# Adjacency product in two steps on one core: v turned by VectorE and spread by ScalarE, wide sums of nine panels left in PSUM, narrow and wide step as one run

## The chip, the cores and the metric

The kernel runs on one core of one Trainium2 chip. The metric is device microseconds of one execution; three timed runs of the kernel before gave 395.97 to 396.31 us, with a median of 396.29 us.

## The reference, cut to what matters

```python
h = jnp.maximum(_layernorm(x, axis=-1), 0.0)                                  # 5120 x 64
u = par_u[0] * par_u[1] * (diag_u[:, None] * h[:2048] @ W_u) + h[:2048]
i = par_i[0] * par_i[1] * (diag_i[:, None] * h[2048:] @ W_i) + h[2048:]
e = jnp.concatenate([u, i], axis=0)
g = adj @ (adj.T @ e)                                                         # adj is 5120 x 5120, f32
out = x + (g - mean(g)) * rsqrt(var(g) + 1e-05) * ln_gamma + ln_beta + h
```

Nearly all the work is in the two products with adj, in fp32. adj is 105 MB and is read from HBM once.

## The kernel before, in words

adj is walked in ten panels of 512 columns. A panel lies in `work[:, p % 2]` as 40 tiles of 128 rows, and comes in ten loads of 1 MB (four tiles each, semaphores `adj_in`), issued by SP. Two panels fit, so the loads of panel p + 2 wait until the second product has read panel p (`step_done`).

For each panel two products are formed. The first is v = adj.T @ e for the panel's columns: `add_pairs` (L522) adds the 40 tiles, two at a time ("a pair", of which there are twenty), into one half of a PSUM bank, `v_sum[p % 2]`, 64 output rows for the left and 64 for the right half of the columns. Each fp32 matmul shows as two issued instructions in the profile, so a pair is eight of them. As soon as a pair has been added, VectorE transposes its two tiles in place in 32 x 32 blocks (`turn`, L390), which makes them fit for the second product.

The second product, h += adj[:, panel] @ v, then runs on the turned tiles with four row groups of 32 partitions, each with its own PSUM bank `h_sum[g]`. It needs v in blocks, a block of 32 rows by 64 in each row group: ScalarE copies v out of PSUM (`take_v`, L318), TensorE transposes it (`flip_v`, L530), and ScalarE writes it four times, shifted by a row group each time, into `v_rep` (L326 to L332). The second product is cut in a wide step (32 tiles, 512 columns a matmul, L551) and a narrow step (8 tiles, 256 columns, L578), since a bank holds only 16 tiles of each half. After each, VectorE adds the four banks to the sums in SBUF, `h_acc` (`take_h`, L400 and L403).

The order on TensorE is written out by hand. For panel p it is: four pairs of panel p (`WIDE_AT`), the wide step of panel p - 1, the other sixteen pairs of p, the narrow step of p - 1, and `flip_v(p)`. Panel 1 has no pairs ahead of the wide step. For the last panel the wide step is cut in two half steps of 16 tiles (L565), so that the layer norm of the first tiles (`center_group`, L622) can begin early; then comes the last narrow step, and the final norm of its tiles (L647).

Ahead of the panels, five chunks of x are normed, turned by TensorE (`flip_rows`, L499), read by ScalarE (`take_turned`, L296), multiplied with W_u or W_i (`multiply`, L510), and scaled and added into `e`. These links stand in each engine's queue in a fixed order, mixed with the pairs and turns of panel 0.

Of the kernel before, what the change touches and what calls it, by code (L numbers as in the profile page):

```python
# [10 lines left out]
P = 128  # L11
# [10 lines left out]
def build(nc, x, adj, W_u, diag_u, par_u, W_i, diag_i, par_i, ln_gamma, ln_beta, out):  # L22
# [9 lines left out]
    JB = W // P  # L32
# [7 lines left out]
    WIDE_AT = 4  # L40
    TAKE_AT = 16
    LAST_STEP = 2 * (PANELS - 1)

    with ExitStack() as ctx:
# [16 lines left out]
        v_rep = sb("v_rep", [P, G, JB, D])  # L61
        v_t = sb("v_t", [P, W // 2])
# [20 lines left out]
        turned = v_rep[:].rearrange("p s j d -> p (s j d)").rearrange("p (b k r) -> p b k r", b=2, k=4)  # L83
# [5 lines left out]
        v_flip = bank("v_flip")  # L89
        spare = bank("spare")  # L90

        flip_bank = [h_sum[0], h_sum[1], v_sum[1], v_flip, spare]
        late = [v_sum[0], v_sum[1], v_flip, spare]
        fin_bank = [h_sum[0], h_sum[1], late[0], late[1]]
# [3 lines left out]
        w_in = sem("w_in")  # L98
# [9 lines left out]
        norm_in = sem("norm_in")  # L108
        adj_in = [[sem(f"adj_in{b}_{k}") for k in range(GROUPS)] for b in range(2)]
# [22 lines left out]
        v_taken = sem("v_taken")  # L132
        v_flipped = sem("v_flipped")
        v_ready = sem("v_ready")
        step_done = sem("step_done")
# [38 lines left out]

        def group_rows(t, m):
            return t[:, 0:2 * WIDE, :].rearrange("p (b h m k) d -> p b m k h d", b=2, h=2, m=2)[:, m // 2, m % 2]
# [7 lines left out]
        def _(sp):  # L184
            def load_x(c):
                sp.dma_start(xr[:, chunk(c), :], tiles_of(x_users, x_items, CHUNK * c, CHUNK)).then_inc(x_in[c], 16)

            def load(p, k):
# [6 lines left out]
            for p in range(PANELS):  # L195
# [78 lines left out]
        def _(act):  # L274
            act.wait_ge(cleared, 1)
            act.dma_start(w_two[0:D, 0, 0:D], W_u).then_inc(w_in, 16)
            act.dma_start(diag[:, 0:TU], diag_u.rearrange("(p t) -> p t", t=TU)).then_inc(diag_in, 16)
            act.dma_start(diag[:, TU:T], diag_i.rearrange("(p t) -> p t", t=TI)).then_inc(diag_in, 16)
            act.dma_start(w_two[0:D, 1, 0:D], W_i).then_inc(w_in, 16)
# [24 lines left out]
            act.wait_ge(w_in, 2 * 16)  # L304
            nc.scalar.copy(w_two[D:P, :, D:P], w_two[0:D, :, 0:D]).then_inc(w_copied, 1)  # L305
            for c in range(CHUNKS):
                take_turned(c)
                if c + 1 < CHUNKS:
                    square(c + 1)
                if c == 0:  # L310
                    act.wait_ge(par_spread, 1)
                    nc.scalar.copy(par[:].rearrange("p k n -> p (k n)"), spare[:, 0:4]).then_inc(par_ready, 1)
                root(c)
                clip(c)

            def take_v(p):
                act.wait_ge(pair_added, PAIRS * (p + 1))
                nc.scalar.copy(v_t[:], v_sum[p % 2][:, 0:W // 2]).then_inc(v_taken, 1)  # L318

            def moved(rows, s):  # L320
                return v_rep[rows, s].rearrange("q (h k) d -> q h k d", h=2)

            def repeat_v(p):
                act.wait_ge(v_flipped, p + 1)
                blocks = v_flip[:, 0:JB * D].rearrange("q (k h d) -> q h k d", h=2, d=D)
                nc.scalar.copy(moved(slice(0, P), 0), blocks).then_inc(v_ready, 1)  # L326
                nc.scalar.copy(moved(slice(P // 2, P), 2), blocks[0:P // 2])
                nc.scalar.copy(moved(slice(0, P // 2), 2), blocks[P // 2:P]).then_inc(v_ready, 1)  # L328
                for s in (1, 3):
                    for q in range(G):  # L330
                        g = (q + s) % G
                        last = nc.scalar.copy(moved(slice(SQ * g, SQ * g + SQ), s), blocks[SQ * q:SQ * q + SQ])  # L332
                    last.then_inc(v_ready, 1)

            for p in range(PANELS):
                take_v(p)
# [21 lines left out]
            fin_root(TAIL)  # L358

        @block.vector  # L360
        def _(dve):
# [30 lines left out]
            def take_h(p, narrow):  # L392
                step = 2 * p + narrow
# [277 lines left out]
```

## Time and profile before

| What | Value |
|---|---|
| timed runs | 395.97, 396.29, 396.31 us |
| profiled execution, its own time | 397.91 us |
| its span (first to last instruction) | 396.1 us |
| mean granted TensorE clock | 0.993 of full |
| TensorE busy | 376.5 us (95%) |
| VectorE busy | 288.6 us (73%) |
| ScalarE busy | 59.5 us (15%) |
| GpSimd busy | 39.7 us (10%) |
| adj loads | 100 of 1 MB; 272 GB/s over the span, 380 to 393 while they run |

The span is what the profiler saw between the first and the last instruction; the execution's own time also has what lies around that. Matmuls overlap in the array, so their starts, not their busy time, tell how fast they follow each other; the chain of waits gives each stage the time from its release to the next stage's.

### The profile page before, as it was taken

The numbers are of one execution on the slowest core, as the hardware profiler recorded it, in microseconds if no ns is written. First come the engines' busy times: TensorE is split into PE (matmuls) and PEld (weight loads), VectorE is DVE, ScalarE is ACT, GpSimd is POOL, SyncE is SP. The second block draws the span as 40 slices with busy tenths as digits, with TensorE's granted clock in tenths as the row PEclk, the third lists the DMA queues.
The fourth block names the chain that finished last, engine by engine and source line by source line (L and its number), as shares of the span: only waits on it lengthen the run. The fifth ranks groups of instructions, "written<-read, shape, count | busy, mean of one in ns | idle before, by whom it ended". The sixth has DMA issues, their size and how long they took to land.

```text
span 396.1 us, 12418 instructions
## 1 busy us (share of the span) xinstructions
PE 376.5 (95%) x5826; PEld 222.4 (56%) x5826; DVE 288.6 (73%) x333; ACT 59.5 (15%) x155; POOL 39.7 (10%) x50
## 2 busy tenths in 40 slices
PE   3999699999999999999999999999999999998992
PEld 2766236644664565366446646644664575466881
DVE  4869719992986598298849848892985698298555
ACT  3430400040030004002200400030040004003211
POOL 4635900000000000000000000000000000000055
PEclk9999899999999999999999999999999999999998
DMA  8999999990997499399939957992996599200012
GB/s 258 390 386 382 386 387 387 387 362 18 389 386 285 167 387 386 127 328 386 349 104 390 387 188 265 387 387 60 393 387 253 201 388 387 92 2 2 5 56 79
DMA packets 55443, 108.39 MB, mean 274 GB/s; under 512 B 2368, under 2 KB 3392, under 8 KB 55392
## 3 DMA queue, kind: packets, MB, share of 16 engines
q1 hardware_dynamic: 54816, 107.49, 74.4%
q8 instruction: 45, 0.74, 0.8%
q10 hardware_dynamic: 448, 0.05, 0.1%
q0 software_dynamic: 128, 0.07, 0.1%
q14 instruction: 6, 0.05, 0.0%
HBM read 106.29 MB, written 1.31 MB: 272 GB/s over the span
## 4 chain that ended last, share of the span: by engine, by line
PE 91%; DVE 5%; DMA 1%; ACT 1%; ACTq 0%; issue 0%; POOL 0%; DVEq 0%; POOLq 0%
PE v_sum L522 42%; PE h_sum L551 32%; PE h_sum L578 9%; DVE work L390 3%; PE h_sum L510 2%; PE h_sum L565 2%; PE v_sum L565 2%; DMA w_two<-L_gnn_W_i_dram 1%; PE v_flip L530 1%; PE v_sum L622 1%; PE h_sum L622 1%; DVE fin L453 0%; DVE h_acc L449 0%; ACT v_rep L296 0%; PE v_flip L647 0%
## 5 line engine op out<-in xcount | busy, mean ns | idle before, releaser
L390 DVE STREAM_TRANSPOSE work<-work 128x1024 f32<-128x1024 f32 x200 | 227.5, 1205 | 0.0
L522 PE MATMUL v_sum<-work,e 128*64 128x256 f32 x1600 | 178.4, 382 | 0.0
L522 PEld LDWEIGHTS v_sum<-work,e 128*64 128x64 f32 x1600 | 113.4, 137 | 64.4 <-issue 10.0
L551 PE MATMUL h_sum<-work,v_rep 32*64 32x512 f32 x2304 | 127.3, 594 | 3.0 <-DVE work L390 3.0
L551 PEld LDWEIGHTS h_sum<-work,v_rep 32*64 32x64 f32 x2304 | 50.2, 133 | 75.5 <-issue 72.3
L403 DVE TENSOR_TENSOR h_acc<-h_sum,h_acc 128x512 f32<-128x512 f32 (+1 forms) x64 | 31.2, 550 | 72.1 <-PE h_sum L551 59.5
L318 ACT COPY v_t<-v_sum 128x256 f32<-128x256 f32 x10 | 3.7, 372 | 262.4 <-PE v_sum L522 262.4
L269 POOL TENSOR_TENSOR work<-work,gamma 128x512 f32<-128x512 f32 x4 | 5.1, 1274 | 332.4 <-DVE work L463 332.4
L578 PE MATMUL h_sum<-work,v_rep 32*64 32x256 f32 x1280 | 37.3, 377 | 0.0
L578 PEld LDWEIGHTS h_sum<-work,v_rep 32*64 32x64 f32 x1280 | 28.6, 131 | 7.6 <-issue 3.5
L332 ACT COPY v_rep<-v_flip 32x256 f32<-32x256 f32 x80 | 29.1, 364 | 1.2
L400 DVE COPY h_acc<-h_sum 128x512 f32<-128x512 f32 (+1 forms) x8 | 3.9, 550 | 11.6 <-PE h_sum L551 11.1
L510 PE MATMUL h_sum<-w_two,v_rep 128*128 128x128 f32 x40 | 8.1, 375 | 2.1 <-ACT v_rep L296 2.1
L510 PEld LDWEIGHTS h_sum<-w_two,v_rep 128*128 128x128 f32 x40 | 7.2, 273 | 3.4 <-ACT w_two L305 1.5
L326 ACT COPY v_rep<-v_flip 128x256 f32<-128x256 f32 x10 | 3.7, 372 | 33.2 <-PE v_flip L530 33.2
L565 PE MATMUL h_sum<-work,v_rep 32*64 32x256 f32 x256 | 7.2, 376 | 1.2 <-ACT v_rep L328 1.2
L453 DVE TENSOR_REDUCE fin<-work 128x8 f32<-128x512 f32 x5 | 3.4, 687 | 6.1 <-ACT work L341 4.3
L499 PE MATMUL h_sum<-ident,h_acc 128*128 128x128 f32 x8 | 2.2, 431 | 5.5 <-DVE h_acc L366 5.3
L565 PE MATMUL v_flip<-work,v_rep 32*64 32x256 f32 x64 | 7.4, 376 | 0.0
L565 PE MATMUL spare<-work,v_rep 32*64 32x256 f32 x64 | 7.4, 377 | 0.0
L565 PE MATMUL v_sum<-work,v_rep 32*64 32x256 f32 x128 | 7.3, 376 | 0.0
L565 PEld LDWEIGHTS h_sum<-work,v_rep 32*64 32x64 f32 x256 | 6.0, 131 | 2.2 <-DVE h_acc L403 1.4
(84 smaller groups left out, 124.6 us busy)
## 6 DMA issues: line engine op xcount, KB each, us to landing
work<-adj_dram SPq DMA_DIRECT2D x100, 1024.0 KB, 13.3
xr<-x_dram SPq DMA_DIRECT2D x5, 256.0 KB, 4.8
out_dram<-xr SPq DMA_DIRECT2D x8, 128.0 KB, 1.8
out_dram<-xr SPq DMA_DIRECT2D x1, 256.0 KB, 2.0
gamma<-L_gnn_ln_gamma_dram POOLq DMA_DIRECT2D x1, 32.0 KB, 5.0
beta<-L_gnn_ln_beta_dram POOLq DMA_DIRECT2D x1, 32.0 KB, 5.1
w_two<-L_gnn_W_u_dram ACTq DMA_DIRECT2D x1, 16.0 KB, 3.4
par_row<-L_gnn_par_u_dram POOLq DMA_DIRECT2D x1, 0.0 KB, 3.9
```

The source lines that it names most:

```text
L269: nc.gpsimd.tensor_tensor(z, z, over_tiles(gamma[:], 8), ALU.mult).then_inc(fin_gamma, 1)
L332: last = nc.scalar.copy(moved(slice(SQ * g, SQ * g + SQ), s), blocks[SQ * q:SQ * q + SQ])
L390: nc.vector.transpose(pair, pair).then_inc(pair_turned, 1)
L400: nc.vector.tensor_copy(rows, sums).then_inc(h_taken, 1)
L403: nc.vector.tensor_tensor(rows, sums, rows, ALU.add).then_inc(h_taken, 1)
L510: last = nc.tensor.matmul(h_sum[2 + c % 2][:, P * k:P * k + P], turned[:, c % 2, k, :], w_two[:, kind, :], start=True, stop=True)
L522: last = nc.tensor.matmul(v_sum[p % 2][D * h:D * h + D, 0:W // 2], e[:, t, :], work[:, p % 2, t, W // 2 * h:W // 2 * h + W // 2], start=t ...
L530: last = nc.tensor.transpose(v_flip[:, P * k:P * k + P], v_t[:, P * k:P * k + P], ident[:])
L551: last = nc.tensor.matmul(h_sum[g][D * h:D * h + D, 0:WIDE * SQ].rearrange("d (b t r) -> d b t r", b=2, r=SQ), v_rep[SQ * g:SQ * g + SQ, s ...
L565: last = nc.tensor.matmul(banks[g][D * h:D * h + D, 0:HALF * SQ].rearrange("d (t r) -> d t r", r=SQ), v_rep[SQ * g:SQ * g + SQ, SHIFTS[n], ...
L578: last = nc.tensor.matmul(h_sum[g][D * h:D * h + D, 0:NARROW * SQ].rearrange("d (t r) -> d t r", r=SQ), v_rep[SQ * g:SQ * g + SQ, SHIFTS[n ...
L622: last = nc.tensor.matmul(fin_bank[m][:, P * k:P * k + P], h_acc[:, 4 * m + k].rearrange("p g r -> p (g r)"), center[:], start=True, stop= ...
```

## The change

- v is turned by VectorE. `turn_v` adds the two parts of v (below), and transposes them in 32 x 32 blocks into `v_t`; TensorE's `flip_v` and its bank are gone.
- v is spread by ScalarE. `repeat_v` writes all 16 blocks of v to all four row groups, in 16 copies of 32 x 256. The first eight (`v_ready` 2p + 1) free the first eight blocks, the next eight the others. `v_rep` is now double, one for each panel parity. In the last panel four of the first eight copies are VectorE's.
- The wide sums stay in `h_sum` for the panels 0 to 8 (`start` only at p = 0), and are copied out once, by `take_wide`, after the wide step of panel 8.
- The narrow sums go to the upper halves of `v_sum[0]` and `v_sum[1]` and to two spare banks, and are added to `h_acc` by `take_narrow` as before.
- Narrow and wide step of panel p - 1 stand together, between nine pairs of panel p and the other eleven (`WIDE_AT` 9). As the narrow sums share the banks of v, v is added in two parts: ScalarE keeps the first part (`keep_v`), the second goes to the other half of the bank. For panel 1 the cut is after two pairs, and the wide step comes before the narrow one; in the last panel the narrow step 8 comes after the pairs.
- Loads wait for `wide_done` and `narrow_done` in place of `step_done`. Panel 0 comes in twenty loads of 512 KB, each with its semaphore.
- At the start W_u and W_i have a semaphore each, `multiply(0)` waits for W_u alone, and some links change place. At the end the sums and the norm of the last eight tiles are done in two halves.

```diff
-    WIDE_AT = 4
+    WIDE_AT = 9
+    FIRST_AT = 2
+        v_rep = sb("v_rep", [P, 2, BLOCKS, D])
+        v_t = sb("v_t", [P, BLOCKS // 2, SQ])
+        v_first = sb("v_first", [P, W // 2])
...
+        def rest_sums(p, g):
+            if p == PANELS - 2:
+                return h_sum[g][:, 0:NARROW * SQ]
+            return v_sum[g][:, W // 2:W] if g < 2 else spare[g - 2][:, 0:NARROW * SQ]
...
+            for u in range(PAIRS):
+                load_first(u)
+            for p in range(1, PANELS):
                 for k in range(GROUPS):
                     if p >= 2:
-                        sp.wait_ge(step_done, 2 * (p - 2) + (1 if k < 2 * WIDE // LOAD else 2))
+                        sp.wait_ge(wide_done if k < 2 * WIDE // LOAD else narrow_done, p - 1)
                     load(p, k)
...
+            def keep_v(p):
+                act.wait_ge(pair_added, PAIRS * p + (WIDE_AT if p > 1 else FIRST_AT))
+                if 1 < p < PANELS - 1:
+                    act.wait_ge(narrow_done, p)
+                act.wait_ge(v_turned, p)
+                nc.scalar.copy(v_first[:], v_sum[p % 2][:, 0:W // 2]).then_inc(v_kept, 1)
             def repeat_v(p):
-                act.wait_ge(v_flipped, p + 1)
...
+                act.wait_ge(v_turned, p + 1)
+                at_least(act, wide_done, p - 1)
+                at_least(act, narrow_done, p - 1)
+                for h in range(2):
+                    for g in range(G // 2 if p == PANELS - 1 and h == 0 else G):
+                        for half_d in range(2):
+                            rows, blocks = v_part(p, h, half_d, g)
+                            last = nc.scalar.copy(rows, blocks)
                     last.then_inc(v_ready, 1)
...
+            def turn_v(p):
+                dve.wait_ge(pair_added, PAIRS * (p + 1))
+                at_least(dve, v_ready, 2 * p)
+                rows = v_t[:].rearrange("p j c -> p (j c)")
+                if p == 0:
+                    nc.vector.transpose(rows, v_sum[0][:, 0:W // 2]).then_inc(v_turned, 1)
+                else:
+                    dve.wait_ge(v_kept, p)
+                    nc.vector.tensor_tensor(rows, v_sum[p % 2][:, W // 2:W], v_first[:], ALU.add).then_inc(v_added, 1)
+                    dve.wait_ge(v_added, p)
+                    nc.vector.transpose(rows, rows).then_inc(v_turned, 1)
+            def take_wide():
+                dve.wait_ge(wide_done, PANELS - 1)
                 for g in range(G):
+                    nc.vector.tensor_copy(h_acc[:, 0:WIDE, g, :], h_sum[g][:].rearrange("p (t r) -> p t r", r=SQ)
+                                          ).then_inc(h_taken, 1)
...
-            turn(0, 4, PAIRS)
+            turn(0, 4, TAKE_AT)
+            turn_v(0)
+            turn(0, TAKE_AT, PAIRS)
...
+            for p in range(1, PANELS - 1):
+                ahead = WIDE_AT if p > 1 else FIRST_AT
+                turn(p, 0, ahead)
+                take_narrow(p - 1)
+                turn(p, ahead, TAKE_AT)
+                turn_v(p)
                 turn(p, TAKE_AT, PAIRS)
...
+            def add_pairs(p, first, end, split):
                 if first == 0:
-                    at_least(pe, v_taken, p - 1)
+                    at_least(pe, v_turned, p - 1)
+                    at_least(pe, h_taken, G * (p - 1))
+                if first == split:
+                    pe.wait_ge(v_kept, p)
+                    pe.wait_ge(h_taken, 1 if p == 1 else G * p)
...
-            for p in range(1, PANELS):
-                ahead = WIDE_AT if p > 1 else 0
-                add_pairs(p, 0, ahead)
-                wide_step(p - 1)
-                add_pairs(p, ahead, PAIRS)
-                pe.wait_ge(h_taken, G * (2 * p - 1))
-                pe.wait_ge(pair_turned, PAIRS * p)
-                narrow_step(p - 1, range(G)).then_inc(step_done, 1)
-                flip_v(p)
+            last_p = PANELS - 1
+            add_pairs(1, 0, FIRST_AT, FIRST_AT)
+            wide_step(0)
+            pe.wait_ge(v_kept, 1)
+            narrow_step(0)
+            add_pairs(1, FIRST_AT, PAIRS, FIRST_AT)
+            for p in range(2, PANELS):
+                add_pairs(p, 0, WIDE_AT, WIDE_AT)
+                if p < last_p:
+                    narrow_step(p - 1)
+                wide_step(p - 1)
+                add_pairs(p, WIDE_AT, PAIRS, WIDE_AT)
+            pe.wait_ge(h_taken, SUMS - G)
+            narrow_step(last_p - 1)
```

How the change moves TensorE's stages, one panel in the middle of the program. Before, from the four pairs ahead of a wide step to the flip (`v_sum<-work,e` are the pairs, 512 columns the wide step, `v_flip` the flip):

```order
L522 MATMUL v_sum<-work,e 64x256 x16
L551 MATMUL h_sum<-work,v_rep 64x512 x128
L522 MATMUL v_sum<-work,e 64x256 x64
L578 MATMUL h_sum<-work,v_rep 64x256 x64
L530 MATMUL v_flip<-ident,v_t 128x128 x2
```

With the change, from the last rows of a narrow step to the first of the next (L670, whose rows go in turn to `v_sum` and `spare`):

```order
L670 MATMUL spare<-work,v_rep 64x256 x4
L656 MATMUL h_sum<-work,v_rep 64x512 x128
L633 MATMUL v_sum<-work,e 64x256 x80
L670 MATMUL v_sum<-work,v_rep 64x256 x4
L670 MATMUL spare<-work,v_rep 64x256 x4
```

The flip is gone, wide follows narrow without a stage between, and the eighty matmuls are eleven pairs of one panel and nine of the next.

TensorE's waits at the seam, before (from the flip to the wide step; `adj_in1_0` is the first load of a panel with odd number):

```order
L530 MATMUL v_flip<-ident,v_t 128x128 [waits v_taken]
L530 MATMUL v_flip<-ident,v_t 128x128
L522 MATMUL v_sum<-work,e 64x256 [waits adj_in1_0,v_taken]
L522 MATMUL v_sum<-work,e 64x256 x7
L522 MATMUL v_sum<-work,e 64x256 [waits adj_in1_1]
L522 MATMUL v_sum<-work,e 64x256 x7
L551 MATMUL h_sum<-work,v_rep 64x512 [waits v_ready,pair_turned,h_taken]
```

With the change, from the fourth load of an odd panel to the narrow step:

```order
L633 MATMUL v_sum<-work,e 64x256 [waits adj_in1_3]
L633 MATMUL v_sum<-work,e 64x256 x7
L633 MATMUL v_sum<-work,e 64x256 [waits adj_in1_4]
L633 MATMUL v_sum<-work,e 64x256 x3
L670 MATMUL v_sum<-work,v_rep 64x256 [waits v_ready,pair_turned]
```

Two loads were wanted ahead of the second product of the panel before; now five are.

VectorE in the last panel, with the change (`work<-work` are the turns, L448 is `take_wide`, L515 its share of the spread):

```order
L430 STREAM_TRANSPOSE work<-work 128x1024 [waits pair_added] x13
L448 COPY h_acc<-h_sum 128x16x32 [waits wide_done]
L448 COPY h_acc<-h_sum 128x16x32 x3
L430 STREAM_TRANSPOSE work<-work 128x1024 [waits pair_added] x7
L440 TENSOR_TENSOR v_t<-v_sum,v_first 128x256 [waits v_kept,v_ready,pair_added]
L442 STREAM_TRANSPOSE v_t<-v_t 128x256 [waits v_added]
L515 COPY v_rep<-v_t 32x8x32 [waits v_turned]
```

The first pair behind the last wide step waits on TensorE for `h_taken` 36, a count that these four copies complete.

## Rows read from the trace of the kernel before

**Rows 1.** Page, busy us (share of the span) and instructions of TensorE.

```profile
PE 376.5 (95%) x5826; PEld 222.4 (56%) x5826; DVE 288.6 (73%) x333; ACT 59.5 (15%) x155; POOL 39.7 (10%) x50
```

**Rows 2.** Chain of waits up to the first wide step: start us, us, what.

```profile
2.85 5.41 DMA w_two<-L_gnn_W_i_dram
...
29.22 13.55 DVE work L390 x12
...
42.82 15.38 PE h_sum L551 x256
```

**Rows 3.** Chain of waits, one panel (seven alike follow).

```profile
79.63 3.60 PE v_sum L522 x32
83.23 13.92 PE h_sum L551 x256
97.15 13.96 PE v_sum L522 x128
111.11 3.64 PE h_sum L578 x128
114.75 0.37 PE v_flip L530 x2
```

**Rows 4.** Chain of waits, last flip and first half step.

```profile
363.22 0.38 PE v_flip L530 x2
...
364.80 7.17 PE h_sum L565 x256
```

**Rows 5.** Windows: us, busy us by engine, granted clock, DMA share, GB/s.

```profile
42.25:42.50 0.25, 0.00 (x0) 0.00 (x0) 0.25 (x1) 0.25 (x1) 0.25 (x1) 0.57 1.06 393
43.00:45.50 2.50, 2.50 (x32) 0.76 (x38) 2.50 (x3) 1.02 (x3) 2.42 (x3) 0.50 1.05 388
...
393.00:394.00 1.00, 0.00 (x0) 0.00 (x0) 0.67 (x1) 0.00 (x0) 0.00 (x0) 0.93 0.75 251
```

**Rows 6.** Timeline: start us, us, engine line op, count, idle before and its releaser.

```profile
7.47 0.43 PE L589 MATMUL spare<-par_row,h_acc 128*128 128x4 f32 x2
...
28.35 10.58 PE L522 MATMUL v_sum<-work,e 128*64 128x256 f32 x96
...
41.05 3.00 ACT L332 COPY v_rep<-v_flip 32x256 f32<-32x256 f32 x8
...
79.37 1.42 DVE L400 COPY h_acc<-h_sum 128x256 f32<-128x256 f32 x4 [0.44 <-PE h_sum L578]
...
97.26 2.48 DVE L403 TENSOR_TENSOR h_acc<-h_sum,h_acc 128x512 f32<-128x512 f32 x4 [7.44 <-PE h_sum L551]
...
389.38 1.06 PE L647 MATMUL spare<-center_fold,h_acc 128*128 128x128 f32 x8
```

**Rows 7.** Groups by shape: VectorE's 128x256 additions from PSUM, busy us, mean ns.

```profile
L403 DVE TENSOR_TENSOR h_acc<-h_sum,h_acc 128x256 f32<-128x256 f32 x32 | 11.3, 416 | 12.6 <-PE h_sum L578 12.6
```

**Rows 8.** Loads of L189 in four stretches: count, issue ns, first and last start; landing after issue.

```profile
L189 SPq DMA_DIRECT2D work<-adj_dram x1: 3446/3446/3446, 23.8 to 23.8; - x1
...
DMA to landing us min/median/max: 15.7/15.7/15.7
...
L189 SPq DMA_DIRECT2D work<-adj_dram x5: 368/508/2094, 97.2 to 99.6; - x5
...
DMA to landing us min/median/max: 5.1/10.8/14.8
...
L189 SPq DMA_DIRECT2D work<-adj_dram x5: 368/557/2058, 274.7 to 277.1; - x5
...
DMA to landing us min/median/max: 5.1/9.4/13.5
...
L189 SPq DMA_DIRECT2D work<-adj_dram x5: 367/507/2093, 310.2 to 312.6; - x5
...
DMA to landing us min/median/max: 5.2/9.7/14.9
```

More of the change, by code:

```diff
@@ L88, in build @@
         h_sum = [bank(f"h_sum{g}") for g in range(G)]
[L89 to L94, printed above, removed]
+        spare = [bank(f"spare{b}") for b in range(2)]
+        flip_bank = [h_sum[0], h_sum[1], v_sum[1], spare[0], spare[1]]
+        early = [v_sum[0], v_sum[1], spare[0], spare[1]]
+        late = h_sum
+        fin_bank = [early[0], early[1], late[0], late[1]]
         last_bank = [late[2], late[3]]
         x_in = [sem(f"x_in{c}") for c in range(CHUNKS)]
-        w_in = sem("w_in")
+        w_u_in = sem("w_u_in")
+        w_i_in = sem("w_i_in")
         par_in = sem("par_in")
@@ L108, in build @@
         norm_in = sem("norm_in")
+        first_in = [sem(f"first_in{u}") for u in range(PAIRS)]
         adj_in = [[sem(f"adj_in{b}_{k}") for k in range(GROUPS)] for b in range(2)]
@@ L323, in repeat_v @@
-            def repeat_v(p):
-                act.wait_ge(v_flipped, p + 1)
[L325 to L332, printed above, removed]
+                if c == 0:
+                    act.wait_ge(w_i_in, 16)
+                    nc.scalar.copy(w_two[D:P, 1, D:P], w_two[0:D, 1, 0:D]).then_inc(w_copied, 1)
@@ L416, in _ @@
             inverse(0)
+            var(1)
             take_product(0)
-            var(1)
             center_rows(3)
@@ L449, in take_part, with take_last @@
                     nc.vector.tensor_tensor(rows, sums, rows, ALU.add).then_inc(h_taken, 1)
+            def take_last(half):
+                dve.wait_ge(last_done, 3)
+                for g in range(G):
+                    rows = h_acc[:, WIDE + NARROW // 2 * half:WIDE + NARROW // 2 * half + NARROW // 2, g, :]
+                    sums = early[g][:, NARROW // 2 * SQ * half:NARROW // 2 * SQ * half + NARROW // 2 * SQ]
+                    nc.vector.tensor_tensor(rows, sums.rearrange("p (t r) -> p t r", r=SQ), rows,
+                                            ALU.add).then_inc(h_taken, 1)
             def fin_sum(m, squares):
@@ new lines, in wide_step, with narrow_step @@
+                last.then_inc(wide_done, 1)
+            def narrow_step(p):
+                pe.wait_ge(pair_turned, PAIRS * p + PAIRS)
+                pe.wait_ge(v_ready, 2 * p + 2)
+                for k in range(BLOCKS // 2):
+                    for g in range(G):
+                        for h in range(2):
+                            j = BLOCKS // 2 * h + k
+                            last = nc.tensor.matmul(
+                                rest_sums(p, g)[D * h:D * h + D].rearrange("d (t r) -> d t r", r=SQ),
+                                block_of(p, g, j), rows_of(p, 2 * WIDE, NARROW, g, j),
+                                start=k == 0, stop=k == BLOCKS // 2 - 1)
+                last.then_inc(narrow_done, 1)
@@ new lines, in half_step @@
+            def half_step(b, banks, blocks):
+                for j in blocks:
+                    if b == 0 and j % (BLOCKS // 2) == 0:
+                        pe.wait_ge(v_ready, 2 * last_p + j // (BLOCKS // 2) + 1)
+                    for g in range(G):
+                        for h in range(2):
+                            last = nc.tensor.matmul(
+                                banks[g][D * h:D * h + D, 0:HALF * SQ].rearrange("d (t r) -> d t r", r=SQ),
+                                block_of(last_p, g, j), rows_of(last_p, WIDE * b + HALF * h, HALF, g, j),
+                                start=j == 0, stop=j == BLOCKS - 1)
+                return last
@@ new lines, in rest_step @@
+            def rest_step(banks, blocks):
+                for k in blocks:
+                    for g in range(G):
+                        for h in range(2):
+                            j = BLOCKS // 2 * h + k
+                            last = nc.tensor.matmul(
+                                banks[g][D * h:D * h + D, 0:NARROW * SQ].rearrange("d (t r) -> d t r", r=SQ),
+                                block_of(last_p, g, j), rows_of(last_p, 2 * WIDE, NARROW, g, j),
+                                start=k == 0, stop=k == BLOCKS // 2 - 1)
```

221 lines of the change are left out of this document (111 added, 110 removed).

## The prediction

> **What bounds the kernel now.** I read the page first, then the chain of waits, then the clock by stretches, the timeline at the places that the diff touches, and last the landings of the loads. The page shows TensorE busy for 376.5 us, 95% of the span of 396.1 [rows 1]. The chain of waits says that this is real: from 42.82 us to the end of the last panel's sums it never leaves TensorE, stage after stage [rows 2, 3]. One panel costs 35.49 us there: 3.60 + 13.92 + 13.96 + 3.64 + 0.37 [rows 3], for four pairs, wide step, sixteen pairs, narrow step, flip. The chain leaves TensorE at two ends. Before 42.82 it runs through the weight's load (8.26 us) and, from 29.22, through VectorE's twelve turns [rows 2]. After the last flip at 363.22 the second product starts only at 364.80, behind three copies by ScalarE [rows 4]. So a gain must come out of TensorE's own stages, or out of these ends.
>
> The granted clock is at its full level (2.4 GHz) as long as there is work, but for 42.25 to about 45.7 us, where it is 1.2 GHz [rows 5]. TensorE had done nothing but the short first flip between the end of its pairs at 38.93 [rows 6] and 42.82. The first wide step therefore took 15.38 us where a later one takes 13.92: 1.46 us.
>
> All below is reckoned against the profiled span of 396.1 us. That execution took 397.91 us outside; the timed runs lie at 395.97 to 396.31. I add the difference to their median, 396.29. About 0.2%, 0.8 us, is what a measurement of this kernel can tell from none.
>
> **The change part by part.**
>
> *A, the start.* The first product no longer waits for W_i at 8.26 us: it can follow TensorE's small product of 7.47 to 7.90 [rows 6], 1.4 us earlier than 9.34, and the second flip and the parameters' copy move ahead as well. I followed the chunks link by link with the old durations: turn 4 of panel 0 starts at about 26.1 instead of 29.2. The sure part is 1.4 us, and 3.3 the most I find; I take 3.1, since VectorE's waits in the old chain are for just these links. Then turn 15 ends at 39.7. But now v is turned by VectorE behind it (0.28 us, a quarter of a big turn, of which twelve take 13.55 [rows 2], to 0.42, an operation of this size that reads PSUM [rows 7]; I take 0.4), and eight copies stand before the first block that may be used (3.0 us [rows 6]), where one stood. The wide step starts at 43.1 instead of 42.82: +0.3. Two pairs of panel 1 are done in the gap (-1.8, half of the 3.60 for four [rows 3]). Their load lands at 39.5 [rows 8], so they split the gap into one of some 1.7 us and one of some 1.8 us, and I expect the clock to stay: -1.5. Sum -2.9, with the clock's part -1.5 to 0 and the turns' part from +1.7 worse to 0.2 better.
>
> *B, panel 1.* After narrow step 0 the next pairs wait for VectorE's first copy: 0.11 us from a stage's end to VectorE's start, as at 97.15 to 97.26, then 0.42, and the way back: +0.6 [rows 3, 6, 7]. From that stage end VectorE owes four copies (0.11 + 1.42 [rows 6]) and fourteen turns (15.8) before it can add and turn v (0.9), and ScalarE sixteen copies of 0.375 behind that: 24.3 us. TensorE arrives after 0.6 + 27 pairs of 0.87 = 24.1: +0.2. Sum +0.8 (0.6 to 1.6).
>
> *C, the stages.* Eight flips of 0.37 leave the chain: -3.0 (nothing less: they stood between stages without overlap). Sixteen pairs (128 issues) at 13.96 and four (32) at 3.60 give 0.108 us for an issue and 0.13 for the start of a run [rows 3]; the change has eight runs of pairs fewer, since the second part of a panel and the first of the next are now one: -1.0. Narrow and wide become one run, too. By the half step's 7.17 for 256 issues [rows 4] and the narrow step's 3.64 for 128, an issue is 0.0276 and a start 0.11. I take 0.12 for each of eight joins: -1.0 (0 to -1.3). The sums of nine panels left in PSUM take 32 of VectorE's 128x512 additions away; worth nothing, as VectorE has room once a panel is 35 us. Sum -5.0 (-4.0 to -5.3).
>
> What a start is made of, no row tells. The Trainium skill, "TensorEngine Tiling (Array Packing)", Key Properties, says that changing the tiling mode drains the engine and changing only the tile does not. By that rule the narrow and the wide step, both 32 rows by 64 columns, share one start in full, and the sum stays as it is; were a start the price of new banks instead, the joins would give nothing and the time would be 1.0 us longer.
>
> *D, the tail.* Flip 9 and the copies behind it (363.22 to 364.80) go under narrow step 8, whose 3.64 us cover VectorE's turn (0.9), and the spread shared by two engines (1.5): -1.6. The last sums and roots in halves shorten the end a little: -0.5 (0 to -0.9). Sum -2.1.
>
> *E, a new wait.* In the last panel the pairs after the wide step ask for 36 taken sums, and the last four are VectorE's copies of the wide sums, which can start only when that step is done. Four operations of that size took 2.48 us and began 0.11 behind their stage [rows 3, 6]: TensorE stands 2.6 us. Nothing covers it. +2.6 (2.5 to 2.7).
>
> *F, the loads.* This is the term that decides. SP issues the loads of panel p + 1 when the wide step of p - 1 is done. Before, sixteen pairs, narrow step and flip lay between that and the first of these pairs: 18.0 us [rows 3]. Now only eleven pairs lie there, and pair 8 of the new panel, the first of the fifth load, is due 19 pairs after the wide step: 19 x 8 x 0.108 = 16.4 us, or 16.3 from SP's first issue, which comes 0.1 later. The fifth load lands 2.4 + 14.8 = 17.2 us after the first issue in the first burst shown, 15.9 in the earliest and 17.3 in the latest of seven [rows 8]. That is 0.9, 0 and 1.0 us late, 0.63 in the mean: 4.4 for seven panels (3 to 9), and a new start of the run (0.13) in about five of them: +4.9. Bounds: 0 and 7 x 1.1 = 7.9. I take the mean, as the bursts are the same in size, queue and trigger. A panel then costs about 35.5 us, as before. v is added and turned by 10.6 us after the wide step and ScalarE's sixteen copies (6.0) end at 16.6, while narrow asks for them at 17.3 at the earliest, so they cost nothing.
>
> Sum: -2.9 + 0.8 - 5.0 - 2.1 + 2.6 + 4.9 = -1.7, so 394.6 us.
>
> **The rivals.**
> *The loads are in time* (F is 0): 389.7 us. For it: the earliest burst. Against it: the other two are late by almost a microsecond. 0.12.
> *The start does not move* (slower): if turn 15 still ends near 42.8, the eight copies end at 46.2; the gap in which TensorE has two pairs only grows to 5 us and brings the slow clock back: +3.1 + 1.5, 399.2 us. It decides from where turn 15 ends later than about 41.3: 396.2 without the clock, 397.7 with it. For it: the take of products waits on TensorE in three places of the chain. Against it: W_i's landing heads that chain. 0.13.
> *The clock falls once*, in the start's gaps or in E: 396.1 us. It fell 3.4 us after the last dense product at 38.93, and at the end of the program 3.5 us after TensorE's last at 390.44 [rows 5, 6]; E's 2.6 us are shorter, but not by much. 0.15.
> *Every fifth load is as late as the latest*: +3.0, 397.6 us. 0.10.
> That the change does not do what it says I leave out: the new order shows the joined runs.
>
> **How the numbers follow.** The likeliest case has 0.44, its own range 393.4 to 395.9, and 0.36 of it faster by over 0.8 us. With the loads in time 0.12 and a few of the mixed cases 0.04: faster 0.52. The clock's case is mostly within 0.2%, with 0.08 of the main case and part of the start's: same 0.25. The start and the late loads: slower 0.23. The range runs from 390.8, leaving out most of the first rival, to 397.9, leaving out the worst of the start.
>
> **What would show it.** In the new profile: the first wide step near 43 us at full clock and 13.9 long (A); a TensorE wait on adj loads of 0.3 to 1.1 us ahead of pair 8 of panels 3 to 9 (F), a panel of 35.4 to 35.7 us, no flip in the chain; a 2.6 us wait for VectorE's copies near 348 us (E); half steps right behind narrow step 8 (D). I am wrong if a panel takes 34.8 us (F), if the wide step starts after 45 (A), or if the clock shows another dip.

## The result: slower than before, and the profile after

The changed kernel takes 405.52 us, the median of four runs (404.61 to 406.59); the kernel before, beside it, 396.30. The ratio is 1.0228, with a 95% interval of 1.0193 to 1.0262. I had forecast 394.6 us, and at most 397.9. The profiled execution took 404.61 us with a span of 402.8, where my sum gave a span of 394.4: 8.4 us are to be explained.

First the page after, its rows of TensorE's busy time, of the granted clock, and of the shares of the chain that ended last.

```profile
PE 373.5 (93%) x5806; PEld 230.4 (57%) x5806; DVE 278.9 (69%) x330; ACT 82.5 (20%) x202; POOL 39.6 (10%) x50
...
PEclk9999999999999999999999999999999999999999
...
PE 58%; DMA 23%; DVE 12%; SPq 3%; issue 3%; ACT 0%; DVEq 0%
```

TensorE is busy for 3 us less than before [rows 1], in a span that is 6.7 us longer. The clock shows no dip in this execution. The chain, 91% TensorE before, now runs through the loads for 23% of the span, and for 3% through "issue", which is time in which an engine waited for nothing that the profile shows.

Now the chain of waits after: start in us, length in us, what.

```profile
24.61 13.54 DVE work L430 x12
...
41.97 13.99 PE h_sum L656 x256
...
89.20 0.86 PE h_sum L656 x16
90.06 1.75 issue
91.81 13.21 PE h_sum L656 x240
105.04 0.37 SPq L219
...
107.81 14.27 DMA work<-adj_dram
122.12 1.08 PE v_sum L633 x8
...
126.84 13.84 PE h_sum L656 x256
...
199.44 2.55 PE h_sum L656 x42
202.00 0.52 issue
202.52 12.27 PE h_sum L656 x214
...
237.09 0.83 PE h_sum L656 x8
237.93 0.73 issue
238.66 13.96 PE h_sum L656 x248
252.62 17.42 PE v_sum L633 x160
...
287.56 0.37 SPq L219
...
356.18 2.69 issue
358.87 9.72 PE v_sum L633 x88
368.59 3.64 PE h_sum L670 x128
372.23 0.19 PE v_sum L683 x4
```

Five things stand in these rows.

- The start went as argued, and better: turn 4 of panel 0 at 24.61 where it was at 29.22 [rows 2], the first wide step at 41.97 and 13.99 long, at full clock.
- One panel (from 252.62 to 287.56) has no disturbance at all. It takes 34.94 us where a panel took 35.49 [rows 3]: 20 pairs in 17.42, no flip, narrow and wide step in 17.5.
- In six others pair 8 waits for its load; in the first of them SP issues at 105.04, the fifth load lands at 122.08, 17.04 us later, then 1.08 for the pair. These are F's waits.
- Inside wide steps TensorE stops, after 16 issues at 90.06, after 42 at 202.00, after 8 at 237.93, and the rows name no cause. Nothing of this kind stood in the trace of before, and I had no term for it.
- The wait for the copies of the wide sums is there, 2.69 us at 356.18 (E), and the half steps follow narrow step 8 without a flip, at 372.23 (D).

The list of waits counts TensorE's stops: line, what it waited for, us in total, times, longest.

```profile
PE v_sum L633 <- DMA work<-adj_dram: 7.7, 12, 1.6
PE v_sum L633 <- issue: 3.3, 2, 2.7
PE h_sum L656 <- issue: 3.0, 3, 1.8
```

The three stops of the last row are counted from the end of the matmul before; from issue to issue they are 2.34, 1.11 and 1.32 us, and smaller delays come on top. From a wide step's first issue to the first issue of the run behind it, panels 1 to 7 took 15.91, 13.96, 14.64, 15.45, 15.66, 13.90 and 14.33 us, where an undisturbed one takes 13.88. The excess is 6.7 us. That is the largest part of what I missed, and the experiments had first to say what it is.

**What comes in those stops.** The page has 45 packets on an instruction queue, 0.74 MB, some 16 KB each, before as after. From the packet at 105.2 us to the seventeenth behind it, at 252.1, TensorE issued 2172 matmuls, about 128 a packet: this is TensorE's own program, about 128 matmuls and as many weight loads at a time ("a block" below). First the row of the page, then two windows of the DMA queues (packets, MB, share of 16 engines), 72.75 to 89.25 us and 89.25 to 89.50:

```profile
q8 instruction: 45, 0.74, 0.8%
...
q1 hardware_dynamic: 3062, 6.07, 99.8%
q8 instruction: 1, 0.02, 0.4%
...
q1 hardware_dynamic: 15, 0.03, 29.9%
q8 instruction: 1, 0.02, 27.4%
```

In 16.5 us with the engines full of adj packets but for the last two, one packet of instructions went through, at 72.89. The next starts at 89.28, when the burst ends, and takes 1.10 us (27.4% of 16 engines in 0.25 us). TensorE, stopped since 90.06, goes on at 91.81, 1.4 us after it landed. At 202.52 and 238.66, too, the next issue comes 1.4 and 1.5 us behind a landing. So the theory: **instructions come late**. Counting 127 matmuls to a block, I estimate from the packets' starts that a packet starts 0.2 to 1.6 us behind the end of a block while no loads run, and mostly 2.0 to 3.7 us behind it while they do (a few, behind a stop, later still). With 1.1 and 1.4 that makes up to about 6 us. TensorE uses a block up in 13.7 us of pairs or 6.9 of wide step, but in 3.5 of narrow step.

The Trainium skill, "Runtime: NRT & Kernel Launch", section "Instruction fetch mechanics", says that an engine's instructions are refilled in blocks of 16 KiB, 256 instructions, and that crossing a block is mostly hidden. The size agrees with the packets here. That it is hidden held in the trace of before, where no wide step stops (all but the first take 13.92 us), and does not hold in these rows.

### The profile page after: what moved, and what is told of

The parts are those of the page before. It is cut to its first block, busy times and chain, and to the rows that moved or that the text cites. A ratio compares the mean times of both kernels' runs of the same rounds, so it can differ in the third digit from the quotient of the medians.

```text
span 402.8 us, 12461 instructions
## 1 busy us (share of the span) xinstructions
PE 373.5 (93%) x5806; PEld 230.4 (57%) x5806; DVE 278.9 (69%) x330; ACT 82.5 (20%) x202; POOL 39.6 (10%) x50
## 4 chain that ended last, share of the span: by engine, by line
PE 58%; DMA 23%; DVE 12%; SPq 3%; issue 3%; ACT 0%; DVEq 0%
PE h_sum L656 32%; DMA work<-adj_dram 22%; PE v_sum L633 10%; DVE work L430 10%; PE v_sum L670 6%; SPq L219 3%; PE h_sum L683 2%; PE h_sum L613 2%; PE v_sum L683 1%; PE spare L670 1%; PE h_sum L670 1%; DMA xr<-x_dram 1%; PE h_sum L739 0%; PE v_sum L739 0%; PE v_sum L694 0%
## 5 line engine op out<-in xcount | busy, mean ns | idle before, releaser
L633 PE MATMUL v_sum<-work,e 128*64 128x256 f32 x1600 | 179.2, 381 | 11.1 <-DMA work<-adj_dram 7.7
L368 ACT COPY v_rep<-v_t 32x256 f32<-32x256 f32 x156 | 62.8, 402 | 251.9 <-DVE v_t L442 233.7
L656 PEld LDWEIGHTS h_sum<-work,v_rep 32*64 32x64 f32 x2304 | 57.2, 132 | 70.8 <-issue 69.0
L670 PE MATMUL v_sum<-work,v_rep 32*64 32x256 f32 x512 | 29.7, 377 | 1.1 <-DVE work L430 1.1
L670 PE MATMUL spare<-work,v_rep 32*64 32x256 f32 x512 | 30.0, 377 | 0.2 <-issue 0.2
L670 PEld LDWEIGHTS v_sum<-work,v_rep 32*64 32x64 f32 x512 | 19.9, 132 | 6.4 <-DVE work L430 2.7
L670 PEld LDWEIGHTS spare<-work,v_rep 32*64 32x64 f32 x512 | 19.8, 131 | 0.8 <-issue 0.7
L357 ACT COPY v_first<-v_sum 128x256 f32<-128x256 f32 x9 | 3.3, 372 | 34.3 <-issue 33.0
L448 DVE COPY h_acc<-h_sum 128x512 f32<-128x512 f32 x4 | 2.5, 683 | 7.3 <-PE h_sum L656 7.3
L683 PE MATMUL h_sum<-work,v_rep 32*64 32x256 f32 x256 | 7.4, 376 | 0.0
L440 DVE TENSOR_TENSOR v_t<-v_sum,v_first 128x256 f32<-128x256 f32 x9 | 3.8, 420 | 5.0 <-PE v_sum L633 5.0
L683 PE MATMUL spare<-work,v_rep 32*64 32x256 f32 x128 | 7.1, 375 | 0.0
L683 PE MATMUL v_sum<-work,v_rep 32*64 32x256 f32 x128 | 7.1, 374 | 0.0
L280 POOL TENSOR_TENSOR xr<-xr,h_acc 128x512 f32<-128x512 f32 x5 | 6.4, 1273 | 4.5 <-DMA beta<-L_gnn_ln_beta_dram 4.5
```

The lines of the kernel that those rows point to most:

```text
L280: nc.gpsimd.tensor_tensor(xr[:, chunk(c), :], xr[:, chunk(c), :], hv[:, chunk(c), :], ALU.add).then_inc(xr_step, 1)
L357: nc.scalar.copy(v_first[:], v_sum[p % 2][:, 0:W // 2]).then_inc(v_kept, 1)
L368: last = nc.scalar.copy(rows, blocks)
L440: nc.vector.tensor_tensor(rows, v_sum[p % 2][:, W // 2:W], v_first[:], ALU.add).then_inc(v_added, 1)
L633: last = nc.tensor.matmul(part[D * h:D * h + D], e[:, t, :], work[:, p % 2, t, W // 2 * h:W // 2 * h + W // 2], start=t in (0, 2 * split), ...
L656: last = nc.tensor.matmul(h_sum[g][D * h:D * h + D, 0:WIDE * SQ].rearrange("d (b t r) -> d b t r", b=2, r=SQ), block_of(p, g, j), wide_row ...
```

## The experiments

**1. The loads behind the fifth made small (light_back).** Three tiles of four are left out of the loads 5 to 9 of panels 2 to 9.

```diff
+                count = 1 if p >= 2 and k >= 5 else LOAD
-                sp.dma_start(work[:, p % 2, LOAD * k:LOAD * k + LOAD, :],
-                             tiles_of(adj_users, adj_items, LOAD * k, LOAD)[:, :, W * p:W * p + W]
+                sp.dma_start(work[:, p % 2, LOAD * k:LOAD * k + count, :],
+                             tiles_of(adj_users, adj_items, LOAD * k, count)[:, :, W * p:W * p + W]
```

> Leaves out three tiles of four in each of the loads 5 to 9 of panels 2 to 9; TensorE's program and the loads 0 to 4 are unchanged. The burst is then over by about 18 us after the wide step (5 MB and five quarters: 6.25 MB at 387 GB/s, and 2 us to start), before the narrow and the wide step run. Theory: the gaps inside the wide steps (1.98, 0.7, 1.5, 1.7, 0.4 us over 13.84) are TensorE's own instructions that come late because the adj loads fill the DMA engines: then the gaps go and 405.5 becomes 399.2 (398 to 400.5), the wait ahead of pair 8 staying; if the late loads also slowed the fifth, down to 393. Rival: the gaps come from the change between narrow and wide step (banks, tiles, the run of short matmuls): then they stay, and so does 405.5 but for what the fifth load gains.

Measured: 400.50 us (398.69 to 400.83), at the upper bound of the first theory. The chain of waits:

```profile
88.91 13.80 PE h_sum L657 x256
...
106.20 14.05 DMA work<-adj_dram
120.30 1.08 PE v_sum L634 x8
...
350.57 2.69 issue
353.26 11.09 PE v_sum L634 x88
```

All seven wide steps behind a narrow one take 13.87 to 13.90 us, and no stop is left in one. The wait ahead of pair 8 stays, 0.6 to 1.0 us in every panel, so the late loads did not slow the fifth. The instruction packets around the step of 88.91 start in the windows 86.25 to 86.50 and 89.75 to 90.00, each row with nothing else on the engines:

```profile
q8 instruction: 1, 0.02, 25.7%
...
q8 instruction: 1, 0.02, 25.6%
```

In the changed kernel, whose step began 0.3 us later, the two started at 89.28 and 93.36: the first some 2.7 us later against the same place in the program, the second behind the stop that follows. Loads in flight are needed for the stops. One thing more stands in the chain, and may be why the time is 1.3 us above the expected 399.2: the 88 issues behind the 2.69 us wait took 11.09 us where the changed kernel's took 9.72. I come back to it below.

**2. The narrow step's blocks among those of the wide step (spread).** The loads are whole again; one line of order changes, and `narrow_step` is cut into `narrow_block`s.

```diff
-                if p < last_p:
-                    narrow_step(p - 1)
-                wide_step(p - 1)
+                wide_step(p - 1, (0, 2, 4, 6, 7, 8, 9, 10) if p < last_p else ())
...
                 for j in range(BLOCKS):
...
+                    if j in among:
+                        narrow_block(p, among.index(j))
```

> Edit: the eight blocks of the narrow step stand between blocks of the wide step (behind blocks 0, 2, 4, 6, 7, 8, 9, 10) in place of ahead of it; loads, waits and number of instructions are the same. TensorE then takes 128 issues in 5.3 us or more where it took them in 3.64 us. Theory of late instructions: the delay of a fetch under loads (2.0 to 3.7 us behind the block's start, 1.1 us for its packet, 1.4 us to the next issue) is mostly covered, the gaps fall from 6.3 to under 1.5 us in sum, 405.5 becomes 400 (399 to 401.5). Rival, change of step costs a drain: 16 changes in place of one, at 0.11 us each for eight panels 14 us more, 419; if the changes cost nothing but the gaps have another cause, 405.5.

Measured: 399.98 us (398.75 to 401.35), as the first theory said. The chain of waits, from the first issue to the last of the two steps:

```profile
120.42 1.04 PE h_sum L656 x16
...
133.50 4.38 PE h_sum L656 x80
```

In all of these steps TensorE stops once, 0.38 us at 240.1. Both together take 17.46 us (120.42 to 137.88), what they took one behind the other undisturbed, so a change of step costs nothing that can be seen here: a narrow block of 16 issues between two wide ones takes 0.44 us, the 0.0275 an issue of a whole narrow step. The supply is the same, and the demand is evened out.

**3. The same run of short issues between two bursts (wide_then_narrow).** The wide step goes ahead of the narrow one, both behind eight pairs, and the last panel waits for 32 sums.

```diff
-    WIDE_AT = 9
+    WIDE_AT = 8
...
-                    pe.wait_ge(h_taken, 1 if p == 1 else G * p)
+                    pe.wait_ge(h_taken, 1 if p == 1 else G * min(p, PANELS - 2))
...
-                if p < last_p:
-                    narrow_step(p - 1)
                 wide_step(p - 1)
+                if p < last_p:
+                    narrow_step(p - 1)
```

> The changed kernel with the last panel's wait for 32 sums, the steps behind eight pairs, and the wide step ahead of the narrow one: still one run of the same instructions at the same rate, loads whole, but the short issues now run some 31 to 35 us behind the loads' start, when the burst (27 us) is over. Theory of instructions late under loads: no gap in narrow or wide steps, no wait for the fifth load. Price of this order: the pairs behind the narrow step wait for v's first part to be kept and four sums to be taken, 0.37 + 1.5 + 0.2 = 2.1 us in each of seven panels; a panel is 37.0 us and the time about 403 to 404, with all of the difference to spread8 in that wait. Rival, the joined run itself makes the gaps: 0.4 to 1.7 us remain in most steps, 408.

Measured: 407.27 us (406.45 to 408.36). The price of the order is as reckoned, 2.13 us in each of seven panels, and neither step has a stop: from its first issue to the narrow step's, every wide step of panels 1 to 7 takes 13.78 us, so the joined run alone makes none. By itself this run is the weaker evidence: the next burst sets in during the narrow step (a DMA share of 0.04 from 135.60 to 137.00 us, of 1.04 from 138.00 to 139.29), and the wait behind it gives a late packet 2.13 us more. And the time is 3.3 us over the upper end of the expectation. The windows show where: us, busy us by engine, granted clock, DMA share, GB/s.

```profile
100.68:102.81 2.13, 0.00 (x0) 0.03 (x1) 1.42 (x4) 0.37 (x1) 0.00 (x0) 0.98 1.00 358
102.81:106.10 3.29, 3.29 (x16) 2.13 (x18) 1.25 (x1) 0.00 (x0) 0.00 (x0) 0.50 1.02 358
106.10:121.90 15.80, 15.80 (x154) 10.97 (x150) 14.82 (x15) 5.74 (x15) 0.00 (x0) 1.00 1.05 390
139.29:141.42 2.13, 0.00 (x1) 0.03 (x1) 1.42 (x4) 0.37 (x1) 0.00 (x0) 1.00 1.04 395
141.42:144.80 3.38, 3.38 (x32) 2.73 (x34) 2.26 (x2) 0.00 (x0) 0.00 (x0) 1.00 1.05 390
```

Behind the wait at 100.68 the clock is at half, 1.2 GHz, and 3.29 us hold 16 issues; behind the equal wait at 139.29 it is full, and they hold 32. It fell at the end of three of the seven waits, and the run of 20 pairs there took 19.1 us in place of 17.4: 4.9 us in all.

**4. Where a block of instructions ends (shifted, shifted_more).** If blocks make the stops, these must move with the blocks, and with nothing else.

```diff
+            pe.wait_ge(eps_ready, 1)
+            for _ in range(17):
+                nc.tensor.matmul(spare[1][0:1, 0:1], eps[:], eps[:], start=True, stop=True)
             pe.wait_ge(ident_ready, 1)
```

> The changed kernel with 17 tiny matmuls (one element each, their result unused) at the very start, where TensorE waits until 5.1 us anyway: no work, wait or transfer behind that changes, but every later instruction of TensorE sits 68 places further on in its program (34 of the profile's matmuls, each with its weight load). A panel is 544 matmuls, a fetched block 127, so a panel's place in the blocks moves by 544 - 4 x 127 = 35 from one panel to the next. Theory of late instructions: the gaps are set by where a block ends, so they move one panel forward. The wide steps of panels 1 to 7 took 1.98, 0, 0.7, 1.5, 1.7, 0 and 0.4 us over 13.84; now about 0, 0.7, 1.5, 1.7 to 2.8, 0, 0.4 and a new value, and the two splits seen behind 42 and 8 matmuls of a step come one panel earlier (near 163 and 199 us). The time stays at 405 (404 to 407). Rival, the gaps belong to certain panels, to their data or to the loads' rhythm: they stay where they were, the first at 90 us.

The second kernel has 34 in place of 17.

> As the run before with 34 tiny matmuls, 68 of the profile's: by the theory of late instructions the gaps move two panels forward: about 0.7, 1.5, 1.7 to 2.8, 0, 0.4 and two new values, with the split behind 42 matmuls in the second of these steps and that behind 8 in the third. Rival: they stay where they were.

Measured: 403.38 us (two runs, 402.73 and 404.04; expected were 404 to 407) and 405.37 (404.97 and 405.78). The chain of waits of the first:

```profile
161.14 2.56 PE h_sum L659 x42
163.69 0.34 issue
```

The stop behind 42 issues, at 202.00 in the changed kernel, is now at 163.69, one panel earlier; that behind 8 issues, at 237.93, is at 199.24. With 34 the stop behind 42 issues is at 126.65, another panel earlier. All wide steps, from first issue to the first issue of the next run, in us:

| kernel | panel 1 | 2 | 3 | 4 | 5 | 6 | 7 |
|---|---|---|---|---|---|---|---|
| changed | 15.91 | 13.96 | 14.64 | 15.45 | 15.66 | 13.90 | 14.33 |
| shifted | 13.90 | 14.70 | 15.27 | 15.66 | 13.87 | 14.44 | 15.08 |
| shifted_more | 13.90 | 15.36 | 15.93 | 13.87 | 14.46 | 15.03 | 13.92 |
| light_front (5, below) | 13.90 | 14.01 | 14.67 | 15.32 | 16.74 | 13.90 | 14.47 |
| light_back (1) | 13.90 | 13.87 | 13.87 | 13.87 | 13.87 | 13.87 | 13.87 |

In the two shifted rows the values of the changed kernel stand one and two places further ahead, within 0.3 us. Two entries don't fit: panel 1 of `shifted_more`, where I expected some 0.8 us and there is nothing, and its panel 7, where the stop of 1.58 us fell into the narrow step. Panel 1 is not like the others, as its step runs where the burst is just ending (89 us), and in the changed kernel, too, it took 15.91 us in one execution and, with a later wait removed, 14.82 in another (experiment 6). Counted from the start of the program, the engine runs dry behind issue 982, 2640 and 3150 in the changed kernel, 2130, 2640 and 4298 with 17 tiny matmuls, 1620, 2130, 3788 and 4298 with 34. All these places lie a whole number of some 127.5 issues apart (1620 - 982 is five of them, 2640 - 982 thirteen), the length of a packet: other steps stop, but always at the end of a block. (A panel's 544 matmuls less four blocks of 127 are 36, not the 35 of the expectation; by 127.5 they are 34.) Loads at work, issues that are used up fast, and the end of a block in the wrong place: take any of the three away and the stop is gone. I call that shown. What holds the packet back (its place in a queue, or a late request) the runs don't tell.

**5. The first four loads made smaller (light_front).** One tile of four is left out of each.

```diff
+                count = 3 if p >= 2 and k < 4 else LOAD
```

> Leaves out one tile of four in each of the loads 0 to 3 of panels 2 to 9 (the old tile is used in its place); TensorE's program is unchanged. This brings the fifth load some 2.7 us earlier (4 x 256 KB at 387 GB/s). If TensorE's waits ahead of pair 8 are for that load's bytes, they go in all six panels that have them: the landings came 17.04 to 17.5 us after the wide step, pair 8 ended 1.12 later, against 17.42 for an unbroken run of 20 pairs, in sum 5.9 us. Then 405.5 becomes 399.6 (398.5 to 400.5), with the gaps inside the wide steps (6.3 us in sum) still there. Rival: pair 8 waits for something else that comes at the same time (a fixed delay of the queue): 405.5 stays.

Measured: 399.32 us (eight runs, 397.39 to 400.95), 6.2 less than the changed kernel, as expected. Behind every wide step from panel 1's on, the 20 pairs stand in one run of 17.4 to 17.5 us, as here in the chain of waits:

```profile
105.06 17.42 PE v_sum L634 x160
...
126.18 13.84 PE h_sum L657 x256
```

The stops in the wide steps stay (table). So F's mechanism was the right one: pair 8 waits for the bytes of the fifth load.

**6. The last panel's wait (last_wait).** The one line of experiment 3 that begins with `pe.wait_ge(h_taken`, alone.

> Edit: in the last panel the pairs behind the wide step ask for the 32 narrow sums taken before it, and no longer for the four copies of the wide sums. If the 2.69 us in which TensorE stands at 356.18 in the changed kernel is that wait alone, the span falls by 2.6 to 2.7 us: 405.5 becomes 402.8, and the pairs start within 0.1 us of the wide step's end. Rival: the wait only hides another one right behind it (the load of pair 9, the copy of v's first part), or the sums taken late hold up narrow step 8 by as much: then 405.5 stays within 0.5.

Measured: 400.70 us (400.13 to 400.97), 4.8 less in place of 2.7. The chain of waits has the pairs right behind the step:

```profile
341.31 13.92 PE h_sum L656 x256
355.23 9.65 PE v_sum L633 x88
```

Between the two profiled executions (404.61 and 400.95) it is 3.7 us: the wait, and 1.1 us because the stop at 90 us happened to be shorter (0.66). What the medians differ by beyond that fits a second price of the wait, though the runs without a trace cannot show it. The windows behind it, in the changed kernel and then in light_back:

```profile
358.87:362.30 3.43, 3.43 (x32) 2.79 (x34) 2.31 (x3) 0.00 (x0) 0.00 (x0) 1.00 0.02 5
```

```profile
353.26:356.00 2.74, 2.74 (x14) 1.77 (x16) 0.73 (x1) 0.00 (x0) 0.00 (x0) 0.50 0.02 6
```

In the profiled execution of the changed kernel the clock held. In four of the six profiled executions that have this wait (spread, light_front, light_back, shifted_more) it fell to 0.50 near its end (between 0.6 us before it and 0.9 us behind it), and the 88 issues behind it took 11.1 to 11.4 us in place of 9.7. The other three runs of the changed kernel had a mean clock of 0.987 to 0.994 against 0.999, and took 0.6 to 2.0 us more.

**7. All causes removed (spread8, spread8_first).** Experiments 2 and 6, and `WIDE_AT = 8`, so that nothing of the fifth load is asked for ahead of the two steps. The narrow blocks stand behind blocks 2, 3, 5, 6, 8, 9, 10 and 11.

> Three edits of the changed kernel together: the last panel's wait for 32 sums; the narrow step's blocks between those of the wide step (behind blocks 2, 3, 5, 6, 8, 9, 10, 11); and the steps behind eight pairs of the next panel in place of nine, so that none of the fifth load is asked for ahead of them. If the causes found are all there is, no TensorE wait on adj loads is left in panels 3 to 9, no gap over 0.4 us in a wide step, and a panel is 17.45 (20 pairs) + 17.46 (both steps) = 34.9 us; from the end of the second wide step to the end of the ninth it takes 6 x 34.9 + 31.4 = 241 us where the changed kernel took 251.1, and with 1.9 at 90 us and 2.7 in the last panel the span is 388.1, the time 389.8 (389 to 391.5). Rival: v's blocks are late now, since VectorE turns v one pair later (18.1 us behind the wide step all are there by the changed kernel's rows, wanted at 17.45 for the first half and 20.0 for the second): then TensorE waits on ScalarE ahead of the steps, 0.5 us or more a panel, 393 or above.

The second kernel also puts the first narrow step among the blocks of the first wide step:

```diff
-            wide_step(0)
-            pe.wait_ge(v_kept, 1)
-            narrow_step(0)
+            wide_step(0, (4, 5, 6, 7, 8, 9, 10, 11))
...
             def narrow_block(p, k):
                 if k == 0:
+                    if p == 0:
+                        pe.wait_ge(v_kept, 1)
```

> As spread8, and the first narrow step too stands among the blocks of the first wide step (behind blocks 4 to 11). The wait of panel 1's pairs for VectorE's first copy of the narrow sums (0.58 us) and the gap of 0.25 us in the first narrow step are then covered: 0.8 us less than spread8, 389.0. Rival: VectorE's turns of pairs 16 to 19 and ScalarE's sixteen copies end only near 45.5, and block 4 of the step asks for them at about 46.4: if they are later, the wait moves into the step and the time stays that of spread8 or grows by up to 1 us.

Measured: 388.70 us (388.46 to 389.15), and 388.13 (387.73 to 388.55). To the kernel before, at 396.02 beside them, the ratios are 0.9808 (0.9769 to 0.9846) and 0.9792 (0.9754 to 0.9830): both are faster than both kernels, and the first is 0.3 us below its expected range. In spread8 the chain of waits has one panel as

```profile
101.02 17.42 PE v_sum L633 x160
118.44 2.76 PE h_sum L656 x48
...
135.81 4.25 PE v_sum L633 x37
```

which is 34.79 us (135.81 - 101.02); the others take up to 35.2. From 61 us to the end of the last pairs TensorE has no wait left; the rival, v's blocks late, did not come. The first narrow step among the wide blocks is worth 0.6 of the expected 0.8 us; the runs of the two kernels overlap a little.

## Why the prediction was wrong, step by step

Against the sum's span of 394.4 us, by landmarks of the chain:

| stretch | predicted, us | measured, us | difference |
|---|---|---|---|
| up to the end of the first wide step | 57.0 | 55.96 | -1.0 |
| to the end of the second | 45.3 | 49.08 | +3.8 |
| to the end of the ninth | 245.4 | 251.14 | +5.7 |
| to the end | 46.7 | 46.6 | -0.1 |

- **A, the start: right, and too careful.** The first wide step began at 41.97 where I had 43.1, at full clock. (A's three parts add up to -3.0, not -2.9.) But that the clock holds there is not sure: in light_front it was at 0.50 in the step, from 43 to 46 us, in last_wait and spread8 just ahead of it, from 40 to 42.
- **B, panel 1: too small by 1.1 us.** Its two waits, 0.58 for VectorE's first copy and 1.07 ahead of narrow step 1, are 1.65 where I had 0.8, and 0.25 more lies in the lengths of the runs. ScalarE's sixteen copies took 6.62 us, 0.41 each, where I had 0.375 from copies that read PSUM. The profile puts the second wait down to VectorE's turns. But of the six turns in its row below narrow step 1 asks for the first four, which end near 83.2 us; ScalarE's copies end at 85.34, and the step starts at 85.49. First ScalarE's row of the timeline, then VectorE's of the chain:

```profile
78.72 6.62 ACT L368 COPY v_rep<-v_t 32x256 f32<-32x256 f32 x16 [33.17 <-DVE v_t L442]
...
78.68 6.77 DVE work L430 x6
```

The rest of the 3.8 us is the next point: 2.0 in wide step 1, and 0.7 in narrow step 0, which took 4.34 us (a stop of 0.25 in it stands right behind an instruction packet, too).
- **C, the stages: the step that failed.** Its prices were right: 34.94 us for a panel without waits is 0.55 less than before, nearly the 0.62 a panel of my 5.0. What failed is the sentence "Narrow and wide become one run, too": I gave the joined run the issue rates of stages that stood apart (the narrow step, behind which flip and pairs follow at a quarter of its rate), or that ran without loads (the half step), and looked for its cost only in its start. Joined, behind a stretch of pairs and with loads in flight, it asks for instructions faster than they come, a cost that my sum put at nothing. Experiments 1 to 4 show it for the 6.7 us in the wide steps; the 0.7 in narrow step 0 I count with it because its stop, at issue 600, is three blocks ahead of 982. That is 7.4 us in all, and it alone makes the forecast wrong by more than my range.
- **D, the tail: right in sum.** The half steps follow narrow step 8 at once, and the stretch behind the ninth wide step is 46.6 us where the sum had 46.7.
- **E, the new wait: right in size (2.69 for 2.6), incomplete in price.** I wrote that its 2.6 us were shorter than the pauses ahead of the clock's falls in the trace, and set "the clock falls once" at 0.15. It fell with such a wait in four of six profiled executions, and costs 1.4 to 1.7 us there. The profiled execution of the changed kernel is not one of them, so none of this is in the 8.4 us; the 0.9 by which the median lies over that execution would fit it, which is not shown.
- **F, the loads: right in mechanism, small by 1.0 us.** Six panels waited, not seven. In the one that did not (from 252.62) the load landed 15.9 us behind the burst's first issue, like the earliest before [rows 8]; in the six it landed 17.04 to 17.5 us behind the wide step, near or past the late end (17.3) in place of the mean. The six cost 5.9 us where I had 4.9. (F's own parts, 0.63 for seven panels and 0.13 for five starts, give 5.1.)

Together: 7.4 + 1.1 + 1.0 - 1.0 - 0.1 = 8.4 us. No rival had the stops: each of mine was a transfer of data, a start that stays or the clock. The other price that I gave the joins, a start for every new bank, did not come: a change of bank cost nothing that can be seen (experiment 2).

## What to carry to other kernels

An issue rate read from one stage is a price only as long as the instructions keep up: before joining two stages of short matmuls, reckon how fast the joined run uses up its program (here 128 matmuls in 3.5 us), and whether bulk loads fill the DMA engines in those microseconds. Work of a high issue rate is best spread among work of a low one: that cost nothing here and took 405.5 us to 400.0, and with the two waits gone as well to 388.1. Of a wait on TensorE count a possible fall of the clock as well, even at 2 us.

## What the runs showed of the hardware

- Instruction packets of 16 KB (45 in this program), one for each 128 matmuls or so with their weight loads, take 1.1 us each beside the loads' packets. By my count they start mostly 2.0 to 3.7 us late under loads, against 0.2 to 1.6 without. TensorE stopped behind blocks that it used up in 3.7 to 4.5 us under loads, for up to 2.34 us from issue to issue. The profile calls this "issue".
- The granted clock fell to half (1.2 GHz) with waits of 2.13 us three times in seven, and of 2.69 us four times in six, with dense work before each; with the other waits of the same length it held at 2.4 GHz. What decides between them stays open.
- A change between 32 x 64 blocks of different banks and lengths, 16 of them in a step, showed no cost (17.46 us spread, 17.5 joined).
